# Perceiver block on one Trainium2 core: the row norms of the first attention, from one run of sixteen small products to four groups spread over the stage

## The chip, the core and the metric

The kernel runs on one core of one Trainium2 chip. The metric is the time of the whole program on the device in microseconds (us), the median of several runs. Engines are named as in the profile: PE is TensorE's matrix products (PEld its weight loads), DVE is VectorE, ACT is ScalarE, POOL is GpSimd, SP is SyncE with the DMA queue. L1086 is line 1086 of the kernel before.

## What is computed

A block of three parts on x, 8 batches of 64 tokens with 512 features, each added to a residual: a linear cross-attention over a context of 1601 tokens for each batch, an attention whose weights come from distances between queries, and an attention with eight gated experts. The change lies in the second part, whose "batch" axis is the token axis: for each of the 64 positions the 8 batches attend to one another.

```python
q = jnp.einsum('tbm,mhd->tbhd', x, q_weight)
q_sq = jnp.einsum('tbhd,tbhd->tbh', q, q)
squared_dist = q_sq[:, None] + q_sq[None, :] - 2.0 * jnp.einsum('tbhd,sbhd->tsbh', q, q)
attn_weights = jax.nn.softmax(-squared_dist * inv_sqrt_d, axis=1)
A = jnp.einsum('mhd,nhd->hmn', q_weight, q_weight) * inv_sqrt_d
XA = jnp.einsum('tbm,hmn->tbhn', x, A)
PXA = jnp.einsum('tsbh,sbhm->tbhm', attn_weights, XA)
PXAV = jnp.einsum('tbhm,mhd->tbhd', PXA, v_weight)
```

There are 16 heads of 32 features. `q_sq` is the row norm that the change moves.

## The kernel before, in words

Every engine has its own program, written out by hand in the order in which it runs; semaphores join them. A matrix that needs full precision is split into a high and a low part (`hi`/`lo`, `gh`/`gl`, `wvh`/`wvl`), and one product of such matrices is three on TensorE (`three`, L317 to L319). Features lie on the partitions in four groups of 128 (c = 0 to 3, four heads each), the 512 tokens in four groups of 128 (g = 0 to 3).

The stage of the change runs on TensorE as follows.

- `project_1(1)`, L317 to L319: the queries of tokens 256 to 511, 12 products of 256 columns for each c, into PSUM banks 3, 0, 6, 7 (`q1_bank`). ScalarE takes each finished bank out twice: as it is into `qT` (L648, semaphore `q_done`) and squared into `xn` (L649, `qq_done`).
- `distances(0)`, L1060, L1067, L1077: for c = 0 and 1 a mask (4 products of 512 columns), the norms of the other token (8) and the products of queries with queries (64, in tiles of 32 x 64), into banks 1, 2, 4, 5.
- `half_norms()`, L1086: the norms of the token itself. 16 products, four for each c, with 128 x 128 squares as weights and a mask of four heads as the moving side, so each writes 4 columns. All go to bank 3, whose first 64 columns ScalarE then copies with a factor of -0.5 into `sqb` in one piece (L652).
- `head_values()`, L1097: 16 products of 128 columns, four for each g, into banks 0, 6, 7, 3 (`vv_bank`). The last group waits until the norms are out of bank 3. ScalarE copies groups 0 and 1 out (L661), VectorE groups 2 and 3 (L1549).
- `distances(1)` for c = 2 and 3, then `near_values(0)` and `near_values(1)`, L1113, and `turn_values`, L1123.

The trace counts 32 records where one of these plain 32-bit products of 128 x 128 is written 16 times: each is two passes with a weight load of its own. The same holds for L1077 and L1113 (128 records for 64 products).

Beside it VectorE adds the norms to the distances (`near_add(c)`, L1542, two instructions for each c; it waits for `d_mm` of the distances and `sqb_done` of the norms), ScalarE raises e to the result (`nearness(c)`, L657), and `near_values` needs the exponentials and all four groups of values. `distances(1)` writes the banks that `near_add(0)` and `near_add(1)` read, and so waits for both.

Of the kernel before, what the change touches and what calls it, by code (L numbers as in the profile page):

```python
# [26 lines left out]
ACT = mybir.ActivationFunctionType  # L27
AX_X = mybir.AxisListType.X

P = 128  # L30
# [4 lines left out]
def perceiver_block(nc, a, out):  # L35
# [4 lines left out]
    KC = D // P  # L40
# [6 lines left out]
    D1 = D // H1  # L47
# [3 lines left out]
    NG = S // 16  # L51
# [6 lines left out]
    with ExitStack() as ctx:  # L58
        def sb(name, shape, dt=F32):
            return ctx.enter_context(nc.sbuf_tensor(name, shape, dt))  # L60

        def sem(name):
            return ctx.enter_context(nc.semaphore(name))
# [7 lines left out]
        xn = sb("xn", [P, NT, D])  # L71
        qT = sb("qT", [P, KC, N])
# [14 lines left out]
        headmask = sb("headmask", [P, P])  # L87
        samepos = sb("samepos", [P, 8])
        apart = sb("apart", [P, 8], BF16)
        sqb = sb("sqb", [P, KC, NG, 4])  # L90
# [3 lines left out]
        cb = sb("cb", [P, KC, P])  # L94
# [47 lines left out]
        bank = [ps[:, n, :] for n in range(8)]  # L142
# [15 lines left out]
        q_mm, q_done = sem("q_mm"), sem("q_done")  # L158
# [10 lines left out]
        qq_done, vv_mm, vv_done, samepos_done = (sem(s) for s in ("qq_done", "vv_mm", "vv_done", "samepos_done"))  # L169
        d_mm, d_add, d_exp, sqb_mm, sqb_done, d_rec, nv_mm, nv_done, vv_ones = (  # L170
            sem(s) for s in ("d_mm", "d_add", "d_exp", "sqb_mm", "sqb_done", "d_rec", "nv_mm", "nv_done", "vv_ones"))
# [64 lines left out]
        def q1_bank(c):  # L236

            return bank[(3, 0, 6, 7)[c]]

        def vv_bank(g):  # L240

            return bank[(0, 6, 7, 3)[g]]

        def att_bank(i):

# [32 lines left out]
        def pair(n):  # L278

            return slice(2 * P * n, 2 * P * n + 2 * P)  # L280

        def near_heads_of(c):

            return kv[:, 2 * c:2 * c + 2, :].rearrange("p k n -> p (k n)")

        def near_bank(j):

            return (1, 2, 4, 5)[j]
# [10 lines left out]
        def turn_bank(c):  # L299

            return bank[(0, 3, 1, 2)[c]]

        def natural(t):

            return t.rearrange("p (t s q) -> p s t q", t=B, q=8)

        def grouped(t):

            return t.rearrange("p (s t q) -> p s t q", t=B, q=8)
# [5 lines left out]
        def three(pe, dst, wh, wl, xh, xl, first, last):  # L315

            pe.matmul(dst, wh, xh, start=first, stop=False)  # L317
            pe.matmul(dst, wh, xl, start=False, stop=False)  # L318
            return pe.matmul(dst, wl, xh, start=False, stop=last)  # L319
# [197 lines left out]
        def _(act):  # L517
# [128 lines left out]
            for k in range(KC):  # L646
# [1 line left out]
                act.activation(grouped(qT[:, k, :]), natural(q1_bank(k)[:, :]), ACT.Copy).then_inc(q_done, 1)  # L648
                act.activation(grouped(xn[:, k, :]), natural(q1_bank(k)[:, :]), ACT.Square).then_inc(qq_done, 1)  # L649

            act.wait_ge(sqb_mm, 1)
            act.activation(sqb[:, :, :, :].rearrange("p c g j -> p (c g j)"), bank[3][:, 0:KC * NG * 4], ACT.Copy,  # L652
                           scale=-0.5).then_inc(sqb_done, 1)

            def nearness(c):
                act.wait_ge(d_add, 2 * c + 2)
                act.activation(near_heads_of(c), near_heads_of(c), ACT.Exp, scale=2.0 * INV1).then_inc(d_exp, 1)  # L657

            def values_out(g):
                act.wait_ge(vv_mm, g + 1)  # L660
                act.activation(vv[:, g, :, 0:D1], vv_bank(g)[:, :].rearrange("p (h d) -> p h d", d=D1), ACT.Copy,  # L661
                               scale=INV1).then_inc(vv_done, 1)

            def near_high(c):
                act.wait_ge(pT_mm, c + 1)
                act.activation(natural(wvh[:, c, :]), grouped(turn_bank(c)[:, :]), ACT.Copy).then_inc(pT_hi, 1)

            nearness(0)
            nearness(1)
            values_out(0)  # L670
            values_out(1)
# [68 lines left out]
        def _(pe):  # L740
# [277 lines left out]
            def transposes_1(i):  # L1018

                pe.wait_ge(s_norm[2], i + 1)  # L1020
                for k in range(KC):
                    mm = pe.transpose(bank[xT_bank(1, k)][:, i * P:(i + 1) * P], xn[:, i, k * P:(k + 1) * P], ident[:, :])
                    if i % 2:
                        mm.then_inc(xT_mm, 1)

            def project_1(n):

                for c in range(KC):
                    if n == 0:
                        pe.wait_ge(y_done, (3, 2, 0, 4)[c])  # L1030
                    for k in range(KC):
                        if c == 0:
                            pe.wait_ge(xT_lo, KC + KC * n + k + 1)
                        cols = slice(c * P, (c + 1) * P)
                        mm = three(pe, q1_bank(c)[:, pair(n)], hi[:, k, cols], lo[:, k, cols], gh[:, k, pair(n)], gl[:, k, pair(n)],
                                   k == 0, k == KC - 1)
                    if n:
                        mm.then_inc(q_mm, 1)
# [8 lines left out]
            transposes_1(2)  # L1047
            attend(NT - 1)
            pe.wait_ge(w_lo, 3)
            project_1(0)  # L1050
            transposes_1(3)
            project_1(1)
            def distances(p):

                if p == 0:
# [22 lines left out]
                                               skip_group_check=True)  # L1078
                mm.then_inc(d_mm, 1)

            def half_norms():

                for c in range(KC):
                    pe.wait_ge(qq_done, c + 1)
                    for g in range(NG):
                        mm = pe.matmul(bank[3][:, (c * NG + g) * 4:(c * NG + g) * 4 + 4], xn[:, c, g * P:(g + 1) * P],  # L1086
                                       headmask[:, :].rearrange("p (h d) -> p h d", d=D1)[:, :, 0], start=True, stop=True)
                mm.then_inc(sqb_mm, 1)

            def head_values():  # L1090

                for g in range(NG):
                    if g == NG - 1:
                        pe.wait_ge(sqb_done, 1)
                    for c in range(KC):
                        pe.wait_ge(q_done, KC + c + 1)
                        mm = pe.matmul(vv_bank(g)[:, c * P:(c + 1) * P], qT[:, c, g * P:(g + 1) * P], cb[:, c, :], start=True, stop=True)  # L1097
                    mm.then_inc(vv_mm, 1)

            def near_values(c):  # L1100

# [22 lines left out]
                mm.then_inc(pT_mm, 1)  # L1124

            distances(0)
            half_norms()
            head_values()
            distances(1)
            near_values(0)  # L1130
            near_values(1)
# [71 lines left out]
            for k in range(KC):  # L1203
                mm = three(pe, bank[0][:, :], wg_hi[:, k, :], wg_lo[:, k, :], gh[:, k, :], gl[:, k, :], k == 0, k == KC - 1)
# [100 lines left out]
        def _(dve):  # L1305
# [229 lines left out]
            def near_add(c):  # L1535

                dve.wait_ge(d_mm, c // 2 + 1)
                for m in range(2):
                    if c == 0 and m == 0:
                        dve.wait_ge(sqb_done, 1)  # L1540
                    row = sqb[:, c, :, 2 * m:2 * m + 2].rearrange("p g j -> p j g").unsqueeze(3).broadcast_to([P, 2, NG, S])
                    dve.tensor_tensor(near_heads_of(c)[:, 4 * P * m:4 * P * m + 4 * P].rearrange("p (j g n) -> p j g n", j=2, n=S),  # L1542
                                      ps[:, near_bank(2 * m):near_bank(2 * m) + 2, pair(c % 2)].rearrange("p j (g n) -> p j g n", n=S),
                                      row, ALU.add).then_inc(d_add, 1)
# [228 lines left out]
```

## Time and profile before

| | us |
|---|---|
| median of three timed runs | 594.95 |
| the three runs | 593.56, 594.95, 595.21 |
| the profiled execution, its own time | 591.21 |
| its span from the first to the last instruction | 589.4 |
| TensorE busy in the span | 574.4 |

The profile is of one execution, whose own time is 591.21 us: 1.8 us beyond its span, and 3.7 us under the median of the timed runs. TensorE is busy for 97% of the span, VectorE for 60%, GpSimd for 38% and ScalarE for 34%. A record of TensorE has a length of some 0.25 us where the next starts 0.11 us later, since products are pipelined: how long a group takes is read from the starts. The view by windows gives the clock that was granted to TensorE as a share of 2.4 GHz; 0.50 is 1.2 GHz.

### The profile page before, as it was taken

To read this page: it belongs to the slowest core of one execution; us is meant where nothing else is said; L and a number is where in the kernel's file an instruction comes from. 1 tells how busy PE (TensorE), PEld (TensorE's weight loads), DVE (VectorE), ACT (ScalarE), POOL (GpSimd) and SP (SyncE) were. 2 spreads that over 40 slices of the span, in tenths; PEclk is the share of its full clock that TensorE was granted. 3 is DMA by queue.
4 is the path that set the end of the run, shared out by engine and by line. 5 is a ranking of instruction groups with operands and counts; after the bars stand their busy time and mean duration, and the time that the engine had idled before them with its cause. 6 is when DMAs were issued, how large, how long until landed. Compare 5 with 4: busy or idle time off the path is not lost.

```text
span 589.4 us, 11467 instructions
## 1 busy us (share of the span) xinstructions
PE 574.4 (97%) x4860; PEld 494.4 (84%) x4864; DVE 351.5 (60%) x410; ACT 201.7 (34%) x286; POOL 221.2 (38%) x182
## 2 busy tenths in 40 slices
PE   6999999999999999999999999999999999999997
PEld 6989888898989889797778988978888887888886
DVE  4887771826546182652597257567777446875741
ACT  3544343505234351513602451423341122434320
POOL 2599963565626265560325000203333543000000
PEclk9999999999999999999999999999999999999999
DMA  8763423141213324005102502206822421798601
GB/s 305 275 237 131 152 79 146 71 151 71 76 76 101 122 71 151 1 1 176 35 2 74 152 3 72 66 8 148 219 72 74 140 71 72 173 259 203 151 1 71
DMA packets 25284, 65.76 MB, mean 112 GB/s; under 512 B 2424, under 2 KB 2424, under 8 KB 22304
## 3 DMA queue, kind: packets, MB, share of 16 engines
q1 hardware_dynamic: 25248, 65.23, 35.7%
q8 instruction: 28, 0.46, 0.3%
q14 instruction: 8, 0.07, 0.1%
HBM read 64.05 MB, written 1.18 MB: 111 GB/s over the span
## 4 chain that ended last, share of the span: by engine, by line
PE 79%; DVE 6%; POOL 5%; issue 2%; ACT 1%; POOLq 0%; DVEq 0%
PE ps L317 16%; PE ps L319 15%; PE ps L318 15%; PE ps L823 8%; POOL psum_tmp L455 4%; PE ps L846 3%; PE ps L850 3%; PE ps L838 2%; PE ps L833 2%; PE ps L832 2%; PE ps L902 2%; PE ps L837 2%; DVE stats L1309 1%; PE ps L864 1%; PE ps L1113 1%
## 5 line engine op out<-in xcount | busy, mean ns | idle before, releaser
L455 POOL TENSOR_TENSOR psum_tmp<-psum_tmp,raw 128x512 f32<-128x512 f32 (+1 forms) x88 | 139.9, 1589 | 34.3 <-DVE lo L1336 25.8
L823 PE MATMUL ps<-hi 128*128 128x256 f32 (+3 forms) x416 | 129.7, 313 | 4.8 <-ACT hi L537 4.8
L823 PEld LDWEIGHTS ps<-hi 128*128 128x128 f32 (+1 forms) x416 | 78.9, 190 | 5.3 <-ACT hi L537 4.8
L1336 DVE TENSOR_TENSOR lo<-raw,hi 128x2048 fp32r<-128x2048 f32 (+1 forms) x29 | 61.7, 2159 | 24.4 <-ACT hi L529 24.4
L317 PE MATMUL ps<-hi,gh 128*128 128x512 f32 x192 | 75.7, 394 | 0.0
L319 PE MATMUL ps<-hi,gl 128*128 128x512 f32 x192 | 74.8, 390 | 0.0
L318 PE MATMUL ps<-lo,gh 128*128 128x512 f32 x192 | 74.8, 390 | 0.0
L510 POOL TENSOR_TENSOR sx<-sx,raw 128x512 f32<-128x512 f32 x32 | 41.0, 1290 | 82.3 <-DVE raw L1664 82.3
L710 ACT ACTIVATE hi<-raw 128x2048 fp32r<-128x2048 f32 x14 | 26.8, 1914 | 93.0 <-PE ps L319 83.6
L317 PE MATMUL ps<-wvh,gh 128*128 128x512 f32 x128 | 50.9, 398 | 0.0
L319 PE MATMUL ps<-wvh,gl 128*128 128x512 f32 x128 | 50.0, 391 | 0.0
L318 PE MATMUL ps<-wvl,gh 128*128 128x512 f32 x128 | 49.9, 390 | 0.0
L529 ACT ACTIVATE hi<-raw 128x2048 fp32r<-128x2048 f32 (+1 forms) x29 | 44.0, 1559 | 10.1 <-DMA raw<-in_ctx 10.1
L1670 DVE TENSOR_TENSOR lo<-raw,hi 128x2048 fp32r<-128x2048 f32 x15 | 34.3, 2288 | 20.3 <-ACT hi L710 20.3
L317 PEld LDWEIGHTS ps<-hi,gh 128*128 128x128 f32 x192 | 36.1, 188 | 7.9 <-issue 0.2
L319 PEld LDWEIGHTS ps<-hi,gl 128*128 128x128 f32 x192 | 36.1, 188 | 7.6
L545 ACT ACTIVATE par<-ps 128x512 f32<-128x512 f32 x14 | 7.6, 596 | 101.3 <-PE ps L850 101.3
L318 PEld LDWEIGHTS ps<-lo,gh 128*128 128x128 f32 x192 | 36.1, 188 | 7.2
L437 POOL TENSOR_TENSOR rstd<-vareps,expo 128x1 f32<-128x1 f32 x16 | 11.9, 744 | 79.6 <-DVE vareps L1313 79.6
L846 PE MATMUL ps<-lo,hi 128*128 128x512 f32 (+1 forms) x104 | 41.5, 399 | 0.0
L850 PE MATMUL ps<-lo,hi 128*128 128x512 f32 (+1 forms) x104 | 41.2, 396 | 0.0
L571 ACT ACTIVATE mb<-ps 128x512 f32<-128x512 f32 x32 | 19.2, 602 | 63.1 <-PE ps L319 63.1
(218 smaller groups left out, 1197.6 us busy)
## 6 DMA issues: line engine op xcount, KB each, us to landing
raw<-in_ctx SPq DMA_DIRECT2D x23, 1024.0 KB, 4.8
raw<-in_ve SPq DMA_DIRECT2D x8, 1024.0 KB, 5.3
raw<-in_oe SPq DMA_DIRECT2D x8, 1024.0 KB, 5.4
wk<-gm_rows SPq DMA_DIRECT2D x8, 512.0 KB, 9.1
g<-gm_rows SPq DMA_DIRECT2D x8, 512.0 KB, 9.7
raw<-in_ctx SPq DMA_DIRECT2D x8, 130.0 KB
xres<-in_x SPq DMA_DIRECT2D x1, 1024.0 KB, 9.8
mb<-in_WqT SPq DMA_DIRECT2D x1, 1024.0 KB, 13.5
```

The source lines that it names most:

```text
L317: pe.matmul(dst, wh, xh, start=first, stop=False)
L318: pe.matmul(dst, wh, xl, start=False, stop=False)
L319: return pe.matmul(dst, wl, xh, start=False, stop=last)
L455: pool.tensor_tensor(psum_tmp[0:k, :], (raw[:, 0, :] if t == 1 else psum_tmp[0:k, :]), raw[0:k, t, :], ALU.add).then_inc(ctx_sum, 1)
L510: pool.tensor_tensor(v, v, tmp[:, i % 2, :].rearrange("p (h k) -> p h k", k=D2), ALU.add).then_inc(v_added, 1)
L529: act.activation(hi[0:k, r, :], raw[0:k, r, :], ACT.Copy).then_inc(ctx_hi, 1)
L710: act.activation(hi[:, half(w % 2), :], raw[:, half(w % 2), :], ACT.Copy).then_inc(w_hi, 1)
L823: pe.matmul(dst, hi[0:kk, t, cols], x, start=start and opens, stop=stop and closes, skip_group_check=True)
L846: pe.matmul(mir[:, 0, :], w, lb, start=start, stop=stop, skip_group_check=True)
L850: mm = pe.matmul(mir[:, 1, :], w, lb, start=start, stop=stop, skip_group_check=True)
L1336: dve.tensor_tensor(lo[0:k, r, :], raw[0:k, r, :], hi[0:k, r, :].bitcast(F32), ALU.subtract).then_inc(ctx_lo, 1)
L1670: dve.tensor_tensor(lo[:, half(w % 2), :], raw[:, half(w % 2), :], hi[:, half(w % 2), :].bitcast(F32), ALU.subtract).then_inc(w_lo, 1)
```

## The change

The sixteen products of the norms are cut into four groups of four, one for each c, and each group stands elsewhere on TensorE. `half_norms(c)` for c = 0 runs inside the query projection, ahead of its last feature group; c = 1 behind that group, ahead of the first distances. c = 2 and 3 run between the groups of the value products, which `head_values(g)` now issues one g at a time. Norms of c = 0 and 1 go to bank 3, those of c = 2 and 3 to bank 0 (`norm_bank`), and the values to banks 6, 7, 3, 0. The copy into `sqb` becomes two of 32 columns (`norms_out(m)`), the second behind `nearness(0)` on ScalarE. VectorE waits for the first copy before `near_add(0)` and for the second before `near_add(2)`. No product, copy or element is added or taken away but for the one copy that becomes two.

```diff
--- before.py
+++ after.py
@@ -239,7 +239,11 @@
 
         def vv_bank(g):
 
-            return bank[(0, 6, 7, 3)[g]]
+            return bank[(6, 7, 3, 0)[g]]
+
+        def norm_bank(c):
+
+            return bank[(3, 0)[c // 2]]
 
         def att_bank(i):
 
@@ -648,9 +652,11 @@
                 act.activation(grouped(qT[:, k, :]), natural(q1_bank(k)[:, :]), ACT.Copy).then_inc(q_done, 1)
                 act.activation(grouped(xn[:, k, :]), natural(q1_bank(k)[:, :]), ACT.Square).then_inc(qq_done, 1)
 
-            act.wait_ge(sqb_mm, 1)
-            act.activation(sqb[:, :, :, :].rearrange("p c g j -> p (c g j)"), bank[3][:, 0:KC * NG * 4], ACT.Copy,
-                           scale=-0.5).then_inc(sqb_done, 1)
+            def norms_out(m):
+
+                act.wait_ge(sqb_mm, m + 1)
+                act.activation(sqb[:, 2 * m:2 * m + 2, :, :].rearrange("p c g j -> p (c g j)"), norm_bank(2 * m)[:, 0:2 * NG * 4],
+                               ACT.Copy, scale=-0.5).then_inc(sqb_done, 1)
 
             def nearness(c):
                 act.wait_ge(d_add, 2 * c + 2)
@@ -665,7 +671,9 @@
                 act.wait_ge(pT_mm, c + 1)
                 act.activation(natural(wvh[:, c, :]), grouped(turn_bank(c)[:, :]), ACT.Copy).then_inc(pT_hi, 1)
 
+            norms_out(0)
             nearness(0)
+            norms_out(1)
             nearness(1)
             values_out(0)
             values_out(1)
@@ -1023,9 +1031,19 @@
                     if i % 2:
                         mm.then_inc(xT_mm, 1)
 
-            def project_1(n):
-
-                for c in range(KC):
+            def half_norms(c):
+
+                pe.wait_ge(qq_done, c + 1)
+                for g in range(NG):
+                    col = (c % 2 * NG + g) * 4
+                    mm = pe.matmul(norm_bank(c)[:, col:col + 4], xn[:, c, g * P:(g + 1) * P],
+                                   headmask[:, :].rearrange("p (h d) -> p h d", d=D1)[:, :, 0], start=True, stop=True)
+                if c % 2:
+                    mm.then_inc(sqb_mm, 1)
+
+            def project_1(n, cs):
+
+                for c in cs:
                     if n == 0:
                         pe.wait_ge(y_done, (3, 2, 0, 4)[c])
                     for k in range(KC):
@@ -1047,9 +1065,12 @@
             transposes_1(2)
             attend(NT - 1)
             pe.wait_ge(w_lo, 3)
-            project_1(0)
+            project_1(0, range(KC))
             transposes_1(3)
-            project_1(1)
+            project_1(1, range(3))
+            half_norms(0)
+            project_1(1, range(3, KC))
+            half_norms(1)
             def distances(p):
 
                 if p == 0:
@@ -1078,24 +1099,16 @@
                                                skip_group_check=True)
                 mm.then_inc(d_mm, 1)
 
-            def half_norms():
-
+            def head_values(g):
+
+                if g == 0:
+                    pe.wait_ge(qq_done, KC)
+                if g >= 2:
+                    pe.wait_ge(sqb_done, g - 1)
                 for c in range(KC):
-                    pe.wait_ge(qq_done, c + 1)
-                    for g in range(NG):
-                        mm = pe.matmul(bank[3][:, (c * NG + g) * 4:(c * NG + g) * 4 + 4], xn[:, c, g * P:(g + 1) * P],
-                                       headmask[:, :].rearrange("p (h d) -> p h d", d=D1)[:, :, 0], start=True, stop=True)
-                mm.then_inc(sqb_mm, 1)
-
-            def head_values():
-
-                for g in range(NG):
-                    if g == NG - 1:
-                        pe.wait_ge(sqb_done, 1)
-                    for c in range(KC):
-                        pe.wait_ge(q_done, KC + c + 1)
-                        mm = pe.matmul(vv_bank(g)[:, c * P:(c + 1) * P], qT[:, c, g * P:(g + 1) * P], cb[:, c, :], start=True, stop=True)
-                    mm.then_inc(vv_mm, 1)
+                    pe.wait_ge(q_done, KC + c + 1)
+                    mm = pe.matmul(vv_bank(g)[:, c * P:(c + 1) * P], qT[:, c, g * P:(g + 1) * P], cb[:, c, :], start=True, stop=True)
+                mm.then_inc(vv_mm, 1)
 
             def near_values(c):
 
@@ -1124,8 +1137,12 @@
                 mm.then_inc(pT_mm, 1)
 
             distances(0)
-            half_norms()
-            head_values()
+            head_values(0)
+            half_norms(2)
+            head_values(1)
+            half_norms(3)
+            head_values(2)
+            head_values(3)
             distances(1)
             near_values(0)
             near_values(1)
@@ -1536,8 +1553,8 @@
 
                 dve.wait_ge(d_mm, c // 2 + 1)
                 for m in range(2):
-                    if c == 0 and m == 0:
-                        dve.wait_ge(sqb_done, 1)
+                    if c % 2 == 0 and m == 0:
+                        dve.wait_ge(sqb_done, c // 2 + 1)
                     row = sqb[:, c, :, 2 * m:2 * m + 2].rearrange("p g j -> p j g").unsqueeze(3).broadcast_to([P, 2, NG, S])
                     dve.tensor_tensor(near_heads_of(c)[:, 4 * P * m:4 * P * m + 4 * P].rearrange("p (j g n) -> p j g n", j=2, n=S),
                                       ps[:, near_bank(2 * m):near_bank(2 * m) + 2, pair(c % 2)].rearrange("p j (g n) -> p j g n", n=S),
```

On TensorE, from the last products of the query projection to the second distances, the order before is this (`headmask,xn` are the norms, `cb,qT` the values, `apart,identb` the mask of the distances):

```order
L317 MATMUL ps<-gh,hi 128x256
L318 MATMUL ps<-gl,hi 128x256
L319 MATMUL ps<-gh,lo 128x256
L1060 MATMUL ps<-apart,identb 128x512 x4
L1067 MATMUL ps<-xn,neghalf 64x512 x8
L1077 MATMUL ps<-qT 64x64 x64
L1086 MATMUL ps<-headmask,xn 128x4 x16
L1097 MATMUL ps<-cb,qT 128x128 x16
L1060 MATMUL ps<-apart,identb 128x512 x4
L1067 MATMUL ps<-xn,neghalf 64x512 x8
```

With the change the first group of norms stands ahead of the last 12 products of the projection, of which three are shown:

```order
L321 MATMUL ps<-gh,hi 128x256
L322 MATMUL ps<-gl,hi 128x256
L323 MATMUL ps<-gh,lo 128x256
L1039 MATMUL ps<-headmask,xn 128x4 x4
```

and the rest of the stage, from the last two of those 12 on, reads:

```order
L321 MATMUL ps<-gh,hi 128x256
L322 MATMUL ps<-gl,hi 128x256
L323 MATMUL ps<-gh,lo 128x256
L1039 MATMUL ps<-headmask,xn 128x4 x4
L1081 MATMUL ps<-apart,identb 128x512 x4
L1088 MATMUL ps<-xn,neghalf 64x512 x8
L1098 MATMUL ps<-qT 64x64 x64
L1110 MATMUL ps<-cb,qT 128x128 x4
L1039 MATMUL ps<-headmask,xn 128x4 x4
L1110 MATMUL ps<-cb,qT 128x128 x4
L1039 MATMUL ps<-headmask,xn 128x4 x4
L1110 MATMUL ps<-cb,qT 128x128 x8
L1081 MATMUL ps<-apart,identb 128x512 x4
```

So the sixteen norms in one row between the distances and the values have become four fours with 12 projection products, one set of distances and four value products between them.

On ScalarE, the copy of the norms, the exponentials and the copies of values stand so before, from the last squares on:

```order
L648 ACTIVATE qT<-ps 128x512 [waits q_mm]
L649 ACTIVATE xn<-ps 128x512
L652 ACTIVATE sqb<-ps 128x64 [waits sqb_mm]
L657 ACTIVATE kv<-kv 128x1024 [waits d_add] x2
L661 ACTIVATE sx<-ps 128x16x32 [waits vv_mm] x2
L657 ACTIVATE kv<-kv 128x1024 [waits d_add] x2
```

and with the change:

```order
L652 ACTIVATE qT<-ps 128x512 [waits q_mm]
L653 ACTIVATE xn<-ps 128x512
L658 ACTIVATE sqb<-ps 128x32 [waits sqb_mm]
L663 ACTIVATE kv<-kv 128x1024 [waits d_add]
L658 ACTIVATE sqb<-ps 128x32 [waits sqb_mm]
L663 ACTIVATE kv<-kv 128x1024 [waits d_add]
L667 ACTIVATE sx<-ps 128x16x32 [waits vv_mm] x2
L663 ACTIVATE kv<-kv 128x1024 [waits d_add] x2
```

The second norms copy now stands between the first and the second exponentials, and the two copies of values are behind it.

## Rows read from the trace of the kernel before

**Rows 1.** The cores view, and from the page TensorE's busy time and clock strip.

```profile
core 0: 589.4 us, clock 0.997
...
PE 574.4 (97%) x4860; PEld 494.4 (84%) x4864; DVE 351.5 (60%) x410; ACT 201.7 (34%) x286; POOL 221.2 (38%) x182
PEclk9999999999999999999999999999999999999999
```

**Rows 2.** What TensorE waited for from 318 to 360 us: total, times, longest.

```profile
PE ps L1123 <- DVE mb L1558: 0.7, 1, 0.7
PE ps L317 <- DVE gl L1508: 0.6, 1, 0.6
```

**Rows 3.** Windows by stage: length, busy time of each engine (instructions), granted clock, DMA.

```profile
324.02:329.88 5.86, 5.86 (x48) 5.82 (x48) 3.35 (x5) 5.26 (x9) 0.28 (x2) 1.00 0.77 209
329.88:333.33 3.45, 3.45 (x150) 2.22 (x149) 0.00 (x0) 1.08 (x2) 0.00 (x0) 1.00 0.82 291
333.33:337.20 3.87, 3.87 (x37) 3.87 (x33) 0.00 (x0) 0.00 (x0) 0.00 (x0) 0.93 0.02 4
337.20:342.21 5.01, 5.01 (x34) 5.00 (x35) 3.17 (x5) 3.27 (x5) 0.00 (x0) 0.72 0.02 3
342.21:345.64 3.43, 3.43 (x150) 2.20 (x148) 0.69 (x1) 0.04 (x1) 0.00 (x0) 1.00 0.00 0
345.64:349.49 3.85, 3.85 (x133) 3.81 (x128) 3.00 (x6) 1.06 (x1) 0.00 (x0) 1.00 0.02 4
```

**Rows 4.** Windows: the same two stages, cut where the granted clock changes.

```profile
333.33:336.63 3.30, 3.30 (x35) 3.30 (x30) 0.00 (x0) 0.00 (x0) 0.00 (x0) 1.00 0.03 5
336.63:340.04 3.41, 3.41 (x17) 3.41 (x18) 2.33 (x4) 1.24 (x2) 0.00 (x0) 0.50 0.02 5
340.04:342.21 2.17, 2.17 (x22) 2.16 (x21) 0.84 (x2) 2.03 (x4) 0.00 (x0) 1.00 0.00 0
```

**Rows 5.** Timeline of TensorE in four stretches: first start, length, line, products.

```profile
333.33 3.58 PE L1086 MATMUL ps<-headmask,xn 128*128 128x4 f32 x30
...
337.20 0.77 PE L1097 MATMUL ps<-cb,qT 128*128 128x128 f32 x2
...
337.20 2.91 PE L1097 MATMUL ps<-cb,qT 128*128 128x128 f32 x12
...
339.90 2.47 PE L1097 MATMUL ps<-cb,qT 128*128 128x128 f32 x20
```

**Rows 6.** Timeline of TensorE: first split products after a wait.

```profile
324.02 0.39 PE L317 MATMUL ps<-gh,hi 128*128 128x256 f32 x1 [0.60 <-DVE gl L1508]
324.25 0.28 PE L318 MATMUL ps<-gl,hi 128*128 128x256 f32 x1
324.37 0.29 PE L319 MATMUL ps<-gh,lo 128*128 128x256 f32 x1
```

**Rows 7.** Timeline of ScalarE: last evacuation, norms copy, exponentials, value copies.

```profile
330.57 0.59 ACT L649 ACTIVATE xn<-ps 128x512 f32<-128x512 f32 x1
337.38 0.22 ACT L652 ACTIVATE sqb<-ps 128x64 f32<-128x64 f32 x1 [6.22 <-PE ps L1086]
339.03 2.25 ACT L657 ACTIVATE kv<-kv 128x1024 f32<-128x1024 f32 x2 [1.43 <-DVE kv L1542]
341.19 1.06 ACT L661 ACTIVATE sx<-ps 128x512 f32<-128x512 f32 x2
```

**Rows 8.** Timeline of VectorE in the same stage: additions, value copies.

```profile
337.71 2.48 DVE L1542 TENSOR_TENSOR kv<-ps,sqb 128x512 f32<-128x512 f32 x4 [9.24 <-ACT sqb L652]
341.51 0.69 DVE L1549 TENSOR_SCALAR sx<-ps 128x512 f32<-128x512 f32 x1 [1.33 <-PE ps L1097]
342.41 0.69 DVE L1549 TENSOR_SCALAR sx<-ps 128x512 f32<-128x512 f32 x1 [0.20 <-PE ps L1097]
345.75 1.29 DVE L1542 TENSOR_TENSOR kv<-ps,sqb 128x512 f32<-128x512 f32 x2 [2.65 <-PE ps L1077]
```

## The prediction

> **What bounds the kernel now.** I read the cores view and the page first: TensorE is busy for 574.4 of 589.4 us, and the strip of its clock shows a 9 in every one of its 40 slices [rows 1]. A slice is 14.7 us long, so a short fall can hide in it, and the mean of 0.997 hints at one: 0.003 x 589.4 = 1.8 us of clock are missing somewhere. Next, the waits around the change: from 318 to 360 us TensorE waited in three places for 1.5 us in all, the last one for VectorE ahead of the second turn of values, 0.7 us [rows 2]. None lies between 329.88 and 342.21, where the norms are. So by waits there is nothing to gain here: the same products in another order on an engine that never stands still.
>
> The windows by stage say otherwise. The granted clock is 1.00 in the projection, in the first distances and in all that follows, but 0.93 in the norms and 0.72 in the values [rows 3]. Cut at the edges, it is 1.00 up to 336.63, 0.50 up to 340.04 and 1.00 again [rows 4]: one stay of 3.41 us at 1.2 GHz. Before it fell TensorE had run 30 of the 32 norm passes, products of 4 columns and nothing else, for 3.3 us without a gap [rows 4, 5]; before it rose again it had run some 13 passes of the values, 128 columns each. The price is seen in the pace. Norms: 30 passes in 3.58 us, less about 0.3 us for the length of the last, are 0.112 us each. Values after the rise: 20 from 339.90 to 342.21, 0.116 each. Values in the fall: 12 from 337.20 to 339.90, 0.225 each [rows 3, 5]. Work at the low level takes twice as long, so the fall costs half of 3.41 us. The other way round it is the same: 64 passes at 0.112 are 7.17 us, and the stage took 342.21 - 333.33 = 8.88, a loss of **1.7 us**. That is nearly all the clock that the mean misses.
>
> **The change, part by part.**
>
> *Norms in four groups (TensorE).* No product comes or goes. What changes is that no row of 32 such passes is left: eight (0.9 us) are followed by the 12 products of 256 columns of the projection's last feature group (12 x 0.12 = 1.4 us [rows 6]), eight by the distances, eight by eight value passes, eight by sixteen. The fall comes where this row stands and nowhere else in the stage [rows 3, 4]; I take it that with the row the fall goes, and 1.7 us with it. That is the ceiling too: no wait of TensorE is removed that could give more. The lower bound is nothing, a fall that comes all the same.
>
> *New boundaries (TensorE).* Four times a group of norms now gives way to something else, where it was once. A change of kind can cost a late weight load. Two rows bound it. Behind the norms the first two value passes and the ten that follow show it: 2.91 - 0.77 = 2.14 us for ten is 0.214 each, twelve of these are 2.57, and the twelve took 2.70 [rows 5]: 0.13 us at the low level, 0.07 at the full one. The first split product of a row starts its second 0.23 us later instead of 0.12 [rows 6], so 0.11, though after a wait. A gain is excluded: norms and values both go at the pace of their weight loads, which fill 3.87 of 3.87 and 5.00 of 5.01 us [rows 3], and mixing them takes no load away. I take the row that is the very boundary of norms and values, 0.07 us, for all four, less the one that was there: 4 x 0.07 - 0.07 = **+0.2 us**; the ends are 0 and 4 x 0.11 = 0.4.
>
> *Two copies of the norms (ScalarE).* One more instruction of at most 0.22 us [rows 7] on an engine that idled for 6.2 us ahead of it. But the second copy stands behind the first exponentials and ahead of the second ones and of both value copies, and TensorE's last value group waits for it. With the starts of the trace moved by the groups: norms ahead of the projection's last group shift that group, and then the first distances, by 0.9 each, so these run from about 331.8 to 335.3. The first norms copy is done at 332.4, ScalarE's last square being 0.9 us later than 331.2 [rows 7]. The additions of c = 0 start at 335.4 instead of 337.71, two of them last 1.24 [rows 8], and the first exponentials, 1.1 us [rows 7], end at 337.8. On TensorE value group 0 ends at 336.2, norms 2 at 337.1, value group 1 at 338.1 (a boundary in it), norms 3 at 339.0, so the fourth norms are out at 339.0, the copy runs to 339.4 (0.18 from 337.20 to 337.38 to notice, 0.22 to copy [rows 3, 7]), and the last value group wants it at about 339.9. Slack 0.5 us: **nothing**. Behind it the second exponentials end at 340.5 and the value copies at 341.6. The second distances start at 340.8 and end at 344.3 (3.43 [rows 3]), and `near_values(0)` needs all that only then: slack 2.7 us.
>
> *Earlier additions (VectorE).* They start 2.3 us earlier and nobody waits for them: the second distances, which need them, come at 340.8, and they end at 337.9. The next additions hang on the second distances, as before [rows 8], and the wait of 0.7 us ahead of the second turn [rows 2] stays: it is made of VectorE's chain behind those distances. It is what is late next.
>
> *Banks and queues.* Values 0 and 1 now go into the banks of the projection's c = 2 and 3, whose squares are out at 332.1, before the 335.3 at which they are wanted: nothing. No DMA and nothing on GpSimd or SP is moved, and what they do next hangs on later steps, which move with TensorE.
>
> **Sum.** -1.7 + 0.2 = -1.5 us: the span goes from 589.4 to 587.9 and the profiled execution's own 591.2 to 589.7. The median of the timed runs is 3.7 us above that execution; I carry the difference over, 594.95 - 1.5 = **593.5 us**. That is 0.25%, under the 0.3% which is about what a measurement of this kernel can tell from no change.
>
> **A rule against it.** TensorE stood still for nothing from 329.88 to 342.21 [rows 2], and the clock fell there all the same [rows 4]. The Trainium skill, "TensorE: Matmul & The Clock Gate", section "Why this matters for your kernels", tells to avoid gaps between bursts in which TensorE idles. Read by it alone the fall has nothing to do with the norms, moving them returns nothing, and rival B below is the outcome; the trace, which has no such gap here, speaks against that reading.
>
> **The rivals.**
>
> *A. The fall is not in most timed runs.* One profile shows one execution. The timed runs lie 593.56 to 595.21, 1.65 us apart, which is just the price of the fall, so some may be without it. Then the medians gain little or nothing: between 594.95 - 0.7 and 594.95 + 0.2. For it: that spread. Against it: two of the three lie high, and the one execution that shows its clock has the fall.
>
> *B. The fall stays.* The clock falls in the new order too, at one of the groups of norms. 1.7 us is lost as before, and 0.2 is added: 595.15 us. Against it: the second distances and the first `near_values`, tiles of 32 x 64 and 64 x 64 and nothing else, ran for 7.3 us at 1.00 [rows 3].
>
> *C. It falls twice (slower).* Once around the two groups in the projection and again among the values: two falls for one are +1.7, the boundaries +0.2, so 596.9 us. It is decided by whether the clock also falls where norms and other products come by turns, which no row of before shows. `near_values` already goes round its PSUM banks at 1.00 [rows 3], so I give it little. The Trainium skill, "TensorE: Matmul & The Clock Gate", section "A second HAM failure mode: psum-queue depth-cycling", tells of a clock that swings where products go round the PSUM banks in short groups, which this change makes them do; by that rule C is the outcome, and the trace of before, at 1.00 in `near_values`, speaks against it.
>
> *D. ScalarE's order.* If the second norms copy ends after 339.9, the last value group and all behind it wait, one us for one. It takes first exponentials that end 1.4 us later than worked out. Up to 1 us lost, 594.5 us.
>
> **Chances.** Forecast 0.62, A 0.20, B 0.10, C 0.04, D 0.04. Within the forecast the gain lies between 1.3 and 1.7 us, and a median of few runs moves by half a us or more; a median under 593.17 (0.3%) takes about 0.4 of that case, 0.25 in all. Slower by over 0.3%, above 596.73, is C and a little of B: 0.05. The rest, 0.70, is within. The range of 592.5 to 595.9 takes the full 1.7 us with 0.8 of spread at the low end, and A, B and D with as much at the high end; C is left out.
>
> **What would show it.** Windows over the stage: granted clock 1.00 from the projection to the second distances, and a mean of 0.999 or more; norms passes 0.11 us apart in each group and values too; second distances about 1.4 us earlier than 342.21; additions of c = 0 at 335 to 336; no wait of TensorE on the norms copy; the wait of 0.7 us ahead of the second turn still there. A clock of 0.50 anywhere in the stage makes the forecast wrong, a wait of TensorE on ScalarE its slack, and a profile with the fall gone but the same median its carrying over.

## The result and the profile after

The changed kernel takes 590.68 us, the median of 20 runs (589.49 to 594.05), against 593.99 for the kernel before, also of 20 runs (590.42 to 598.05). The ratio is 0.9953, with a 95% interval of 0.9936 to 0.9969: 3.3 us by the medians, 2.8 by the ratio, where 1.5 was forecast. The time lies 1.8 us under the range of the prediction.

The profiled execution of the change has no fall of the clock; before, the mean was 0.997 [rows 1]. The cores view:

```profile
core 0: 589.8 us, clock 1.000
```

Yet its span is 0.4 us longer than that of before. The windows by stage, which answer to [rows 3, 4], run from the projection to the second distances (length, busy time of PE, PEld, DVE, ACT and POOL with instructions, granted clock, DMA):

```profile
326.14:330.55 4.41, 4.41 (x36) 4.41 (x37) 3.32 (x5) 4.18 (x7) 0.28 (x2) 1.00 0.57 171
330.55:333.69 3.14, 3.14 (x31) 3.14 (x29) 0.03 (x1) 1.70 (x4) 0.00 (x0) 1.00 0.84 317
333.69:337.12 3.43, 3.43 (x150) 2.19 (x150) 0.00 (x0) 0.56 (x2) 0.00 (x0) 1.00 0.38 145
337.12:342.58 5.46, 5.46 (x53) 5.45 (x49) 3.17 (x5) 2.74 (x5) 0.00 (x0) 1.00 0.01 3
342.58:346.02 3.44, 3.44 (x151) 2.21 (x148) 0.69 (x2) 0.43 (x1) 0.00 (x0) 1.00 0.00 0
```

The clock is 1.00 in all of them. From the first product of the projection's second half to the second distances it is 342.58 - 326.14 = 16.44 us, before 342.21 - 324.02 = 18.19: the stage is 1.75 us shorter. Behind it nothing has changed: from the second distances to the end are 589.8 - 342.6 = 247.2 us, before 589.4 - 342.2 = 247.2. So the profiled execution of before had reached the stage 2.1 us earlier (324.02 against 326.14), and that hides the gain in a comparison of two spans.

TensorE in the stage (start, length, line, records; L1039 are the norms, L1110 the values, L1081 the mask of the distances) answers to [rows 5]:

```profile
330.55 0.95 PE L1039 MATMUL ps<-headmask,xn 128*128 128x4 f32 x8
...
332.88 0.95 PE L1039 MATMUL ps<-headmask,xn 128*128 128x4 f32 x8
333.69 1.03 PE L1081 MATMUL ps<-apart,identb 128*128 128x512 bf16 x4
...
337.12 1.16 PE L1110 MATMUL ps<-cb,qT 128*128 128x128 f32 x8
338.12 0.95 PE L1039 MATMUL ps<-headmask,xn 128*128 128x4 f32 x8
338.93 1.14 PE L1110 MATMUL ps<-cb,qT 128*128 128x128 f32 x8
339.90 0.95 PE L1039 MATMUL ps<-headmask,xn 128*128 128x4 f32 x8
340.71 2.03 PE L1110 MATMUL ps<-cb,qT 128*128 128x128 f32 x16
342.58 1.03 PE L1081 MATMUL ps<-apart,identb 128*128 128x512 bf16 x4
```

From the first group of norms to the second are 2.33 us, which is 8 x 0.112 and 12 x 0.12: taken together, the turn to norms and the return to split products cost nothing. A group of norms lasts 0.81 us, the values behind it 0.97 to 1.00, together 16 passes of 0.111. ScalarE, to [rows 7] (norms copy, exponentials, norms copy, exponentials, two value copies), VectorE's first additions, to [rows 8], and TensorE's waits from 326 to 353 us, to [rows 2]:

```profile
334.05 0.20 ACT L658 ACTIVATE sqb<-ps 128x32 f32<-128x32 f32 x1
338.55 1.06 ACT L663 ACTIVATE kv<-kv 128x1024 f32<-128x1024 f32 x1 [4.30 <-DVE kv L1559]
340.89 0.20 ACT L658 ACTIVATE sqb<-ps 128x32 f32<-128x32 f32 x1 [1.28 <-PE ps L1039]
340.99 1.05 ACT L663 ACTIVATE kv<-kv 128x1024 f32<-128x1024 f32 x1
341.94 1.07 ACT L667 ACTIVATE sx<-ps 128x512 f32<-128x512 f32 x2
```

```profile
337.23 2.48 DVE L1559 TENSOR_TENSOR kv<-ps,sqb 128x512 f32<-128x512 f32 x4 [6.65 <-PE ps L1098]
```

```profile
PE ps L1136 <- DVE mb L1575: 0.7, 1, 0.7
PE ps L321 <- DVE gl L1525: 0.6, 1, 0.6
```

The second norms copy ends at 341.09. The last value group, the second half of the 16 passes that start at 340.71, wants it at about 341.7: slack (the time it is ready ahead of its use) 0.6 us, and no wait of TensorE on ScalarE. The additions start with the first distances' end, and the wait of 0.7 us ahead of the second turn is still there.

### The profile page after: what moved, and what is told of

The parts are those of the page before. It is cut to its first block, busy times and chain, and to the rows that moved or that the text cites. A ratio compares the mean times of both kernels' runs of the same rounds, so it can differ in the third digit from the quotient of the medians.

```text
span 589.8 us, 11475 instructions
## 1 busy us (share of the span) xinstructions
PE 573.7 (97%) x4864; PEld 493.2 (84%) x4864; DVE 353.6 (60%) x410; ACT 201.5 (34%) x287; POOL 219.6 (37%) x182
## 4 chain that ended last, share of the span: by engine, by line
PE 82%; DVE 9%; POOL 4%; issue 3%; ACT 1%; DMA 1%; POOLq 0%; DVEq 0%
PE ps L321 16%; PE ps L322 15%; PE ps L323 15%; PE ps L831 9%; POOL psum_tmp L459 4%; PE ps L854 4%; PE ps L858 4%; PE ps L846 2%; PE ps L841 2%; PE ps L840 2%; PE ps L845 2%; PE ps L910 2%; DVE stats L1326 1%; PE ps L872 1%; PE ps L1126 1%
## 5 line engine op out<-in xcount | busy, mean ns | idle before, releaser
L459 POOL TENSOR_TENSOR psum_tmp<-psum_tmp,raw 128x512 f32<-128x512 f32 (+1 forms) x88 | 137.9, 1567 | 34.3 <-DVE lo L1353 25.8
L1359 DVE COPY par<-ps 128x512 f32<-128x512 f32 x8 | 5.5, 692 | 59.6 <-PE ps L858 59.6
```

The source lines that it names most:

```text
L459: pool.tensor_tensor(psum_tmp[0:k, :], (raw[:, 0, :] if t == 1 else psum_tmp[0:k, :]), raw[0:k, t, :], ALU.add).then_inc(ctx_sum, 1)
```

## The experiments

The question was why the medians gain twice what the profile of before shows to be lost. Every run lists its mean granted clock, so the timed runs themselves can be laid side by side. Twelve runs were made, four on each of three chips: nine of other kernels, one of the kernel before and two of the change, each beside runs of the kernel before on the same chip.

**1. The kernel before again**, no edit.

> The kernel before once more, unchanged: a second profile, and the granted clock of each timed run, to see why the median gained 3.3 us where one fall of the clock costs 1.7. A fall of 3.41 us takes 0.0029 off the mean clock of a run. Theory N (the row of sixteen norms draws the clock down, and most runs fall in it longer or more often than the profiled one): mean clock near 0.994 in half of the timed runs or more, 0.997 or 1.000 in the others, and times in steps of about 1.7 us that go with the clock; the profile shows one stay of 3.4 us or one of 6.8 us, beginning in or just behind the norms. Theory S (the rest of the gain is scatter that has nothing to do with this stage: the start of the run, loads): most runs at 0.997 as in the profile, and times that spread by 3 us at the same clock. Ratio 1.000 within 0.002 in both.

Measured: 593.77 us, ratio 0.9997 (0.9974 to 1.0019). This execution reached its first distances at 331.98, and its norms, values and second distances have these windows:

```profile
335.42:338.26 2.84, 2.84 (x31) 2.84 (x26) 0.00 (x0) 0.00 (x0) 0.00 (x0) 1.00 0.03 9
338.26:345.08 6.82, 6.82 (x34) 6.82 (x34) 2.48 (x4) 3.31 (x5) 0.00 (x0) 0.50 0.01 2
345.08:345.93 0.85, 0.85 (x10) 0.84 (x10) 0.69 (x1) 0.00 (x0) 0.00 (x0) 1.00 0.00 0
```

The clock falls after 2.84 us of norms and stays at 0.50 for 6.82 us, through the rest of the norms and most of the values. From the first norm to the second distances are 345.93 - 335.42 = 10.51 us, where [rows 4] had 8.88 with a stay of 3.41. So the profile on which the prediction rests had the shorter of two falls. All timed runs of the two kernels whose clock is on record, those of before from the three chips and this run (the 20 beside the result have no clock), those of the change from its three measurements:

| mean clock of the run | before: runs | median us | change: runs | median us |
|---|---|---|---|---|
| 1.000 | 9 | 590.46 | 31 | 590.55 |
| 0.997 | 20 | 591.92 | 10 | 591.92 |
| 0.994 | 67 | 594.10 | 1 | 594.05 |
| 0.991 and lower | 19 | | 0 | |

At the same clock the two kernels take the same time. 67 of 115 runs of before are at 0.994, which one stay of 6.8 us makes (6.82 x 0.5 / 593 = 0.006), and only 9 at 1.000; of the change 31 of 42 are. Over all of these runs the mean clock is 0.9943 for before and 0.9991 for the change, and 0.0048 x 593 = 2.8 us, the gain by the ratio. Theory N holds, theory S falls. A run's mean clock doesn't say where in the run its falls lie or how many there are; that is read from the profiles alone, one execution each.

**2. The change again, twice**, no edit.

> The change once more, unchanged. Both theories: ratio 0.994 to 0.997. Theory N: mean clock 1.000 in more than half of the timed runs, 0.997 in the others, and a fall that the profile may show lies outside the stage from the projection to the second distances. Theory S: the difference of the medians stays twice as large as the difference of the mean clocks explains (0.0029 for 1.7 us).

> The change, unchanged, on the chip of the other runs of this call, so that it can be laid beside them. Ratio 0.994 to 0.997; mean clock 1.000 in half of the runs or more.

Measured: 590.68 us, 0.9944 (0.9927 to 0.9962), and 590.60 us, 0.9955 (0.9934 to 0.9975). Clock 1.000 in 8 of 10 and in 12 of 12 runs. Neither profile has a fall, so where the falls of the other runs of the change lie is not seen.

**3. The two copies and the banks alone.** The row is one piece again, both copies stand ahead of the exponentials.

```diff
-            project_1(1, range(3))
-            half_norms(0)
-            project_1(1, range(3, KC))
-            half_norms(1)
+            project_1(1, range(KC))
...
-            head_values(0)
-            half_norms(2)
-            head_values(1)
-            half_norms(3)
-            head_values(2)
+            for c in range(KC):
+                half_norms(c)
+            head_values(0)
+            head_values(1)
+            head_values(2)
```

> The sixteen norms in one row behind the first distances, as before, but with the banks of the change and the copy in two pieces, both ahead of the first exponentials. Theory N: nothing comes of the copies and banks: ratio 0.999 to 1.001, clock 0.994 in most runs as before, the profile with a stay at 0.50 in or behind the norms. Rival W (the gain comes from the earlier copy and from the additions that it releases): 0.994 to 0.997.

Measured: 593.74 us, 1.0007 (0.9978 to 1.0036), no run of 12 at 1.000. Its norms and values:

```profile
335.40:338.53 3.13, 3.13 (x33) 3.13 (x29) 0.84 (x2) 0.20 (x1) 0.00 (x0) 1.00 0.02 5
338.53:345.36 6.83, 6.83 (x34) 6.83 (x34) 2.07 (x4) 3.17 (x5) 0.00 (x0) 0.50 0.01 2
```

Again 6.83 us at 0.50. The copies and banks bring nothing, and rival W is out: VectorE's additions start 2.29 us after the first norm here (337.69 against 335.40), where in experiment 1 it was 4.80 (340.22 against 335.42), and no time is gained by it.

**4. The halves of the change.** The projection part keeps the two groups there and puts the other eight norms in one row ahead of the values; the values part does the reverse.

```diff
             head_values(0)
-            half_norms(2)
             head_values(1)
-            half_norms(3)
...
+            half_norms(2)
+            half_norms(3)
```

```diff
-            half_norms(0)
...
-            half_norms(1)
...
             distances(0)
+            half_norms(0)
+            half_norms(1)
             head_values(0)
```

> Half of the change: norms of c = 0 and 1 inside and behind the query projection as changed, those of c = 2 and 3 in one row of eight (1.8 us) between the first distances and the values; banks and copies as changed. Theory N (the uninterrupted row of norms draws the clock down, and its length decides how often and how long): a row half as long falls seldom, one stay at most; clock 1.000 in half of the runs or more, ratio 0.994 to 0.997. If the sparse stretch counts with its neighbours (tiled distances ahead of the norms): some runs fall, ratio 0.996 to 0.998. If every group must be broken up: 0.998 to 1.000.

> The other half: norms of c = 0 and 1 in one row of eight behind the first distances, those of c = 2 and 3 between the value groups as changed; banks and copies as changed. Theory N: as the projection part alone, 0.994 to 0.997, clock mostly 1.000. If norms among values still count as one stretch with the row ahead of them (eight norms, eight value passes, norms, values): falls in many runs, 0.997 to 1.000.

The projection part: 590.82 us, 0.9957 (0.9933 to 0.9982), 8 of 12 runs at 1.000. Its profile has its fall at 301 us, far ahead of the norms, while the eight norms and all values run at 1.00:

```profile
301.37:304.79 3.42, 3.42 (x20) 2.80 (x19) 3.32 (x7) 0.00 (x0) 0.99 (x1) 0.50 0.00 0
337.92:343.38 5.46, 5.46 (x53) 5.45 (x49) 3.17 (x5) 3.17 (x5) 0.00 (x0) 1.00 0.01 3
```

The values part: 593.56 us, 1.0005 (0.9974 to 1.0036), 2 of 12 runs at 1.000. First the eight norms, the first values and the first of the next norms, then the stay:

```profile
334.23:337.39 3.16, 3.16 (x34) 3.16 (x29) 0.87 (x2) 0.20 (x1) 0.00 (x0) 1.00 0.02 5
337.39:347.63 10.24, 10.24 (x50) 8.53 (x57) 3.00 (x5) 3.17 (x5) 0.00 (x0) 0.50 0.01 2
```

It lasts 10.24 us and takes in norms, values and the start of the second distances. So one half brings all of the gain that can be measured and the other, alone, none. Norms between values are no remedy while eight norms stand between the tiled distances and them. The projection part came out as theory N expected; the expectation of theory N for the values part failed.

**5. One group in the projection**, twelve norms in a row behind the first distances.

```diff
             half_norms(0)
             project_1(1, range(3, KC))
-            half_norms(1)
...
             distances(0)
+            half_norms(1)
+            half_norms(2)
+            half_norms(3)
             head_values(0)
-            half_norms(2)
             head_values(1)
-            half_norms(3)
```

> Only the norms of c = 0 go into the projection; c = 1, 2, 3 stand in a row of twelve (24 passes, 2.7 us) behind the first distances. With eight there (the projection part alone) no profile and 0.996; with sixteen, as before, two thirds of the runs have a stay of 6.8 us. Theory N with the length of the row deciding: between the two, ratio 0.996 to 0.999, mean clock 0.995 to 0.998. If taking any group out is enough: 0.994 to 0.997 and 1.000 in most runs.

Measured: 593.04 us, 0.9991 (0.9970 to 1.0012), 4 of 12 runs at 1.000. The profile is of one of the runs without a fall. Taking any group out is not enough. That the length of the row counts is not shown: the time can't be told from that of before, the clocks hardly (4 of 35 runs of before on this chip are at 1.000), and the values part, with no more than eight norms in a row, gains nothing. What does order these kernels is how many of the sixteen norms are left between the first and the second distances, in one row or not. With sixteen left, 9 of 115 runs (before), 0 of 12 (experiment 3) and 2 of 12 (the values part) are at 1.000; with twelve, 4 of 12; with eight, 8 of 12 (the projection part) and 31 of 42 (the change). That eight among values do better than eight in a row is not shown.

**6. The row whole, in another place**: between value groups 1 and 2. The banks of the values change order with it.

```diff
-            return bank[(0, 6, 7, 3)[g]]
+            return bank[(6, 7, 0, 3)[g]]
...
-            half_norms()
-            head_values()
+            head_values(range(2))
+            half_norms()
+            head_values(range(2, NG))
```

> All sixteen norms still in one row, but between the value groups 1 and 2 instead of behind the first distances; one copy, as before. Theory N: a fall in or behind the row as before, 1.7 us a fall, ratio 0.999 to 1.001. If it is the neighbourhood that matters (the tiled products of the distances just ahead of the norms), the fall goes: 0.994 to 0.997. The additions of c = 0 start about 1.8 us later than before, with slack, so nothing else moves.

Measured: 592.04 us, 0.9967 (0.9947 to 0.9986), 1 of 12 runs at 1.000. Windows of the values ahead, the norms, and the norms' end with the values behind:

```profile
334.36:336.25 1.89, 1.89 (x21) 1.89 (x17) 0.00 (x0) 0.00 (x0) 0.00 (x0) 1.00 0.05 9
336.25:339.50 3.25, 3.25 (x32) 3.25 (x31) 0.00 (x0) 0.00 (x0) 0.00 (x0) 1.00 0.00 0
339.50:342.91 3.41, 3.41 (x18) 3.41 (x18) 2.44 (x5) 1.28 (x2) 0.00 (x0) 0.50 0.02 5
```

Neither expectation is met in full: the ratio is the one expected without a fall, but the fall hasn't gone. Eleven of 12 runs are at 0.997 or 0.996, and the profile has one stay of 3.4 us where before mostly has 6.8, so a good half of the gain is there. The row draws a fall here too. What stands ahead of it, 16 value passes or the tiled distances, or how few values are left behind it, may decide how long the fall lasts; which of them does is not shown.

**7. Wider norms.** Nothing is moved on TensorE. Each product streams every head 8 or 16 times, and the copy takes one of them. The weight loads are the same. The edit for 32 columns is shown; the one for 64 is that of experiment 8, on the kernel of experiment 3, whose two banks and two copies it has.

```diff
-    mm = pe.matmul(bank[3][:, (c * NG + g) * 4:(c * NG + g) * 4 + 4], xn[:, c, g * P:(g + 1) * P],
-                   headmask[:, :].rearrange("p (h d) -> p h d", d=D1)[:, :, 0], start=True, stop=True)
+    mm = pe.matmul(bank[3][:, (c * NG + g) * 32:(c * NG + g) * 32 + 32], xn[:, c, g * P:(g + 1) * P],
+                   headmask[:, :].rearrange("p (h d) -> p h d", d=D1)[:, :, 0:8], start=True, stop=True)
```

> The order of before, but each norm product has 32 moving columns instead of 4 (every head eight times, one of the eight is copied out); the weight loads that set its pace are the same, 0.112 us a pass. If the clock follows how long TensorE runs this row of products, whatever they stream: as before, ratio 1.000, a fall in or behind the norms. If it is the 4 columns of each: the clock stays at 1.00 through norms and values and the ratio is that of the change, 0.994 to 0.997, without moving a product. A rival W (the gain comes from additions and exponentials that start earlier) expects 1.000, since the order is that of before.

> As the run with two copies alone, the row in one piece, but each norm product streams 64 columns instead of 4 (every head sixteen times, one is copied out); weight loads set the pace, 0.112 us a pass, as before. The run with 32 columns gave 0.998 with clocks of all kinds, between both readings. If the 4 columns are what the clock answers to: it stays at 1.00, clock 1.000 in most runs, ratio 0.994 to 0.997, though no product has moved. If it is the row as such or its weight loads: ratio 0.999 to 1.001 and 0.994 in most runs.

With 32 columns: 592.86 us, 0.9980 (0.9957 to 1.0002), 4 of 12 runs at 1.000, not to be told from no change. Its profile still has a stay behind the norms:

```profile
338.65:342.07 3.42, 3.42 (x17) 3.42 (x17) 2.48 (x4) 1.71 (x3) 0.00 (x0) 0.50 0.02 5
```

With 64 columns: 590.74 us, 0.9964 (0.9936 to 0.9991), 8 of 12 runs at 1.000. The norms, the values, and a later stretch of its profile:

```profile
333.80:337.42 3.62, 3.62 (x37) 3.62 (x33) 1.29 (x3) 0.20 (x1) 0.00 (x0) 1.00 0.02 5
337.42:341.05 3.63, 3.63 (x35) 3.62 (x34) 1.89 (x4) 3.06 (x5) 0.00 (x0) 1.00 0.02 5
349.95:356.77 6.82, 6.82 (x74) 5.88 (x74) 3.59 (x5) 3.30 (x4) 0.00 (x0) 0.50 0.01 2
```

Norms and values take 7.25 us at 1.00, and the second distances start when they end. That is this stage without a fall: 8.88 in [rows 4] is 1.63 more, 10.51 in experiment 1 is 3.26 more. The order on TensorE is that of before to the last product. The kernel differs from that of experiment 3 in the columns alone, and on the same chip that one took 593.74 us with no run of 12 at 1.000. So the gain, nearly that of the change, comes from the columns and the clock: the 4 columns of the norms are the cause, the places only a remedy. A fall can also come elsewhere: this profile has one of 6.82 us from 349.95 on, where the two turns, the last `near_values` and the output projection stand.

**8. Both remedies**, 64 columns in the order of the change and in that of the projection part.

```diff
-                    col = (c % 2 * NG + g) * 4
-                    mm = pe.matmul(norm_bank(c)[:, col:col + 4], xn[:, c, g * P:(g + 1) * P],
-                                   headmask[:, :].rearrange("p (h d) -> p h d", d=D1)[:, :, 0], start=True, stop=True)
+                    col = (c % 2 * NG + g) * 64
+                    mm = pe.matmul(norm_bank(c)[:, col:col + 64], xn[:, c, g * P:(g + 1) * P],
+                                   headmask[:, :].rearrange("p (h d) -> p h d", d=D1)[:, :, 0:16], start=True, stop=True)
```

> The change with norms that stream 64 columns each. If the falls that are left in the change (mean clock 0.997 in 9 of 20 runs) come from the groups of norms: they go, clock 1.000 in nearly all runs, and the time lies up to 0.8 us under the change. If they come from other stages (the profile of the projection part alone has its one fall at 301 us, in the first part of the block): the same as the change within 0.002.

> The projection part alone (c = 0 and 1 in the projection, c = 2 and 3 in a row of eight ahead of the values) with 64 columns a norm product; values in one row, so three boundaries instead of four. If boundaries cost what the prediction took (0.07 us each) and no fall is left in this stage: 0.1 us under the change with 64 columns, which these runs can't tell apart, and under the change by what its falls in this stage cost, if any. Ratio 0.993 to 0.997.

Measured: 590.47 us, 0.9950 (0.9932 to 0.9967), 12 of 12 runs at 1.000; and 591.26 us, 0.9959 (0.9936 to 0.9982), 8 of 12. On the same chip the change itself took 590.60, 12 of 12 at 1.000. None of them can be told from the change, so no version is shown to beat it. The profile of the second has one fall, and from 338.90 on its eight norms and all values run at 1.00 in 5.46 us:

```profile
302.56:305.97 3.41, 3.41 (x19) 2.71 (x16) 3.27 (x8) 0.00 (x0) 0.99 (x1) 0.50 0.00 0
```

That is the place of the fall in the projection part, with 4 columns: in both it begins within half a us of the end of a wait of 1.0 us for VectorE, 30 us ahead of the norms. So the one fall that was seen in each of these two kernels doesn't come from the norms. Whether that holds for the few falls of the change itself stays open, since none of its profiles has one.

## Why the prediction was wrong

That a fall of the clock at the norms is the loss, and that the change ends it, was right. Its size was half of the truth, and the breaking-up of the row, which was to end it, isn't by itself what does so.

- *The fall is the loss, and it goes with the row.* The first half is right: the clock is 1.00 through the stage in all three profiles of the change, and two kernels at the same clock take the same time. The second half came true for the change with some luck. "No row of 32 such passes is left" holds for the values part too, whose longest row has 16 passes, and its profile stays at 0.50 for 10.24 us. What can be measured came with the two groups that left for the projection.
- *"The fall costs half of 3.41 us", 1.7.* Right for the profiled execution (1.63 measured against the stage without a fall), wrong as the term of the sum for the timed runs. The usual run of before stays at 0.50 for 6.8 us, which costs 3.26. This is the step that failed: one fall of one execution was taken for the fall of all of them, and the medians gained 3.3 us (2.8 by the ratio) instead of 1.5.
- *"I carry the difference over."* The 3.7 us between the profiled execution and the median were taken for something that stays. Experiment 1's execution, 594.91, shows what they can be: its second 3.4 us at the low level are 1.6 of them, and it reaches the first distances 2.1 us later (331.98 against 329.88). The first part goes with the change; only the second has nothing to do with it. Of the 2.8 us between the forecast of 593.5 and the measured 590.68, 1.8 are the gain that was too small; the other 1.0 is the median of three runs of before, which lay above that of 20 (594.95 against 593.99). The words "that is the ceiling too" fell with it.
- *Boundaries, +0.2.* Measured: nothing. 16.44 us in the stage is 1.75 less than before, against 1.63 that one fall costs, so there is no loss to be seen, and 2.33 us for eight norms and twelve products leaves none.
- *ScalarE's order, nothing; additions, nothing.* Right: slack 0.6 us against 0.5 forecast, no wait of TensorE, additions at the end of the first distances, the 0.7 us ahead of the second turn unchanged. Experiment 3 has copies and banks by themselves at 1.0007.
- *Rival A* had the scatter of the timed runs right, since it is the clock's, but on the wrong side: it held that most runs lack the fall, and 9 of 115 do. *Rival B*, the fall stays in the new order, is what the values part alone does, not the change. *Rival C* didn't come: the clock is 1.00 in all three profiles of the change.
- *The rule against it.* TensorE was busy for all of the 2.84 us ahead of the fall in experiment 1, and all of the 6.82 in it. The Trainium skill, "TensorE: Matmul & The Clock Gate", section "Why this matters for your kernels", warns of idle gaps between bursts; the runs show a fall without any gap.

## What to carry to other kernels

Look for falls of the granted clock by windows over each stage, since neither the busy share nor a strip of 40 slices shows them, and read what TensorE ran ahead of one: here products that load full weights and stream 4 columns, which look like work and go at 0.112 us a pass. Before pricing such a fall from one profile, compare the profiled execution's own time with the timed runs: where it lies near their lower end, the usual run may lose more than the profile shows (here 1.6 of the 3.7 us between them), and a second profile or the clock of each run is worth having. Two remedies worked here, each alone: take part of the sparse products to another stage (two of four groups into the projection), or let them stream more columns where the weight loads set their pace anyway (64 did; 32 can't be told from no change). Spreading half of the norms among the values, with the other eight still in a row ahead of them, brought nothing.

## What the runs showed of the chip

- The stays at 0.50 that were read lasted 3.41, 6.83 and 10.24 us, and the same program had the first in one execution and the second in another.
- A product that streams 64 columns instead of 4 costs nothing in this row (32 passes from 333.80 to 337.42, 0.113 us each, against 0.112) and gave 0.9964.
- From the second distances to the end every profile without a fall there takes 247.2 or 247.3 us. The three profiles of the change take 12.03 to 12.04 us from the first norms to the second distances, but reach the first norms at 329.16, 329.93 and 330.55: what scatters between these executions at full clock lies ahead of that.
